# Convolution of a conditional residual layer: three rounded passes against one plain fp32 product, with other loads and another hand-over to the MLP

**Profiler page.** The page is one execution under the profiler, slowest core; times in us unless marked ns, Lnnn a source line. Parts: engine busy times, 40 slices in busy tenths (PEclk is TensorE's granted clock), DMA queues, the critical chain, the costliest instruction groups (busy, mean ns, idle before and its releaser), DMA issues.

```text
span 1112.4 us, 19314 instructions
## 1 busy us (share of the span) xinstructions
PE 1040.5 (94%) x6176; PEld 935.1 (84%) x6176; DVE 297.2 (27%) x550; ACT 441.7 (40%) x691; POOL 528.8 (48%) x334
## 2 busy tenths in 40 slices
PE   3577389999999999999999999999999999999997
PEld 3567368899998888889988999988898899889996
DVE  8576212222222222212222222222222122222222
ACT  7544143433344344433344333443444333443331
POOL 0587285444544454544554445545454445444441
PEclk9899789999999999999999999999999999999999
DMA  9687444343424242433333343424243333334320
GB/s 341 224 302 265 148 123 117 99 121 99 121 88 130 64 141 74 132 94 106 102 104 113 90 127 91 121 81 133 65 137 89 113 106 101 104 98 119 106 65 19
DMA packets 100921, 135.52 MB, mean 122 GB/s; under 512 B 26339, under 2 KB 59364, under 8 KB 100900
## 3 DMA queue, kind: packets, MB, share of 16 engines
q1 hardware_dynamic: 99380, 133.35, 39.9%
q10 hardware_dynamic: 1520, 1.92, 0.6%
HBM read 118.21 MB, written 16.99 MB: 122 GB/s over the span
## 4 chain that ended last, share of the span: by engine, by line
PE 93%; DVE 3%; issue 1%; ACT 1%; DMA 1%; SPq 0%; POOL 0%; DVEq 0%; ACTq 0%; POOLq 0%
PE ps L979 45%; PE ps L1021 25%; PE ps L989 7%; PE ps L948 6%; PE ps L1010 3%; PE ps L963 2%; PE ps L969 1%; DVE us_lo L787 1%; PE ps L1034 1%; PE ps L1033 1%; PE ps L997 1%; SPq L188 0%; PE ps L1002 0%; ACT wd_hi L483 0%; DVE xs L701 0%
## 5 line engine op out<-in xcount | busy, mean ns | idle before, releaser
L979 PE MATMUL ps<-wg_hi,x_hi 128*128 128x512 f32 (+2 forms) x768 | 296.6, 386 | 1.7 <-DVE x_lo L832 1.7
L979 PE MATMUL ps<-wg_lo,x_hi 128*128 128x512 f32 (+2 forms) x768 | 290.9, 379 | 0.0
L979 PE MATMUL ps<-wg_hi,x_lo 128*128 128x512 f32 (+2 forms) x768 | 290.7, 379 | 0.0
L444 POOL TENSOR_TENSOR bst<-braw,bst 128x1024 fp32r<-128x1024 f32 (+1 forms) x96 | 213.8, 2227 | 106.7 <-ACT bst L573 106.7
L589 ACT ACTIVATE at_hi<-ps 128x512 fp32r<-128x512 f32 (+1 forms) x96 | 54.1, 563 | 302.6 <-PE ps L1010 301.1
L979 PEld LDWEIGHTS ps<-wg_hi,x_lo 128*128 128x128 f32 x768 | 144.6, 188 | 25.6
L979 PEld LDWEIGHTS ps<-wg_hi,x_hi 128*128 128x128 f32 x768 | 144.9, 189 | 24.0 <-issue 2.1
L979 PEld LDWEIGHTS ps<-wg_lo,x_hi 128*128 128x128 f32 x768 | 145.0, 189 | 21.6
L1021 PE MATMUL ps<-wd_hi,at_hi 128*128 128x288 f32 (+1 forms) x704 | 155.3, 302 | 1.4 <-DVE at_lo L855 1.4
L1021 PE MATMUL ps<-wd_hi,at_lo 128*128 128x288 f32 (+1 forms) x704 | 150.9, 296 | 0.0
L1021 PE MATMUL ps<-wd_lo,at_hi 128*128 128x288 f32 (+1 forms) x704 | 150.3, 295 | 0.0
(11 more groups left out here) (142 smaller groups left out, 1275.4 us busy)
## 6 DMA issues: line engine op xcount, KB each, us to landing
braw<-in_tb SPq DMA_DIRECT2D x256, 128.0 KB, 2.7
braw<-in_tb SPq DMA_DIRECT2D x128, 96.0 KB, 2.4
adraw<-in_tad SPq DMA_DIRECT2D x128, 88.0 KB, 2.0
ur<-in_xT SPq DMA_DIRECT2D x16, 512.0 KB, 4.2
x1p<-yo SPq DMA_DIRECT2D x16, 512.0 KB, 3.3
x_raw<-x1p SPq DMA_DIRECT2D x32, 256.0 KB, 2.7
xb<-in_x SPq DMA_DIRECT2D x32, 256.0 KB, 2.9
agraw<-in_ta SPq DMA_DIRECT2D x128, 64.0 KB, 2.0
```

Source lines behind the costliest of these rows:

```text
L444: sub(v, b_from(p, q), v.bitcast(F32), ALU.subtract).then_inc(s["blo"], 1)
L979: last = mm(bank[:, 0:n], x3s[a][:, k, :], wgs[b][:, k, o:o + n], start=(k == 0 and a + b == 0), stop=False, skip_group_check=True)
```

**Timings so far.**

| what | value |
|---|---|
| time, median of 3 runs | 1116.83 us (1113.99 to 1116.93) |
| the profiled execution: its own time, its span | 1114.27 us, 1112.4 us |
| PE (TensorE) busy | 1040.5 us, 94% of the span |
| VectorE, ScalarE, GpSimd busy | 27%, 40%, 48% |
| convolution, first product to last | 39.9 to 122.9 us |
| first gate product of the MLP | 145.2 us |

**Task.**

```
x: (128, 32, 512) fp32          # batch B, channels C, time T
K[h, l] = 2 Re(sum_n Ct[h, n] exp(dtA[h, n] l))            # one filter per channel, 64 modes
y[b, h] = causal_conv(x[b, h], K[h]) + D[h] x[b, h]        # masked by length[b]
x = x + y
x = x + W1[cond[b]]^T x         # 32 x 32 mix of channels, 16 conditions
x = x + W2[cond[b]]^T x         # a second one with the same conditions
gate, up = x Wg^T + lora, x Wu^T + lora                    # 512 -> 1376, LoRA rank 16, table row idx[b]
x = x + (silu(gate) * up) Wd^T + lora                      # 1376 -> 512
```

**Patch.**

- The convolution multiplies x and the Toeplitz matrix as they are, in plain fp32, one pass; the rounded copies, the rests and the engine work on them are gone.
- All of x is kept on the chip for the convolution: 12 of its 16 pairs of channels are loaded at the start, interleaved with the gate and up weights, into memory that wd_hi and wd_raw later use; the other four follow behind the first Toeplitz loads. The Toeplitz matrices go round four slots of two channels.
- The down weights are loaded after the sixth pair of channels and rounded by ScalarE after channel 24; GpSimd makes the rests of nine weight parts, VectorE of two.
- The data of the first tile (its x, three of the LoRA tables and the first part of the fourth) is loaded during the convolution. Of the convolution's result, this tile's last four channels go straight from SBUF to the tile, the other 28 through DRAM.
- The meeting of all engines is gone; VectorE does the first tile's sum and rest.

```diff
         wg_hi, wg_raw, wg_lo = split_buffers("wg", [P, KT, KW])
-        wd_hi, wd_raw, wd_lo = split_buffers("wd", [P, FT, DW])
-
-        conv = ExitStack()
+        with ExitStack() as early:
+            ua = sbin(early)("ua", [P, NUW, 2, KT * B])
+        wd_hi = sbin(ctx)("wd_hi", [P, FT, DW], F32R)
+        with ExitStack() as early:
+            ub = sbin(early)("ub", [P, NUW, 2, KT * B])
+        with ExitStack() as raw_only:
+            wd_raw = sbin(raw_only)("wd_raw", [P, FT, DW])
+        wd_lo = sbin(ctx)("wd_lo", [P, FT, DW], F32R)
+
+        sb = sbin(ctx)
+        mk = sb("mk", [P, T])
+
+        prep = ExitStack()
+        sb = sbin(prep)
+        wms = sb("wms", [C, NCOND, 2, C])
+        w1s = sb("w1s", [C, NCOND, C])
+        w2s = sb("w2s", [C, NCOND, C])
+        prep.close()
+        sb = sbin(ctx)
+        brs = [sb("braw0", [P, 4 * 2 * P])]
+        bdraw = sb("bdraw", [P, T])
+        mask = sb("mask", [P, GB * RANK])
+        agraw = sb("agraw", [P, GB * WA])
+        adraw = sb("adraw", [P, GB * WAD])
+        x1_hi, xa, x1_lo = split_buffers("x1", [P, T])
+        x1s = [x1_hi, x1_lo]
+        xb = sb("xb", [P, T])
...
+        conv = ExitStack()
         sb = sbin(conv)
-        us = [sb("us_hi", [P, 4, KT * B], F32R), sb("us_lo", [P, 4, KT * B], F32R)]
-        ts_ = [sb("ts_hi", [P, 4, T], F32R), sb("ts_lo", [P, 4, T], F32R)]
-        yo = sb("yo", [P, 4, T])
-        tr = sb("tr", [P, 4, T])
-        ur = sb("ur", [P, 4, KT * B])
-        mk = sb("mk", [P, T])
+        tr = sb("tr", [P, NTP, 2, T])
+        yo = sb("yo", [P, 2, 2, T])
+        ux = sb("ux", [P, C // 2 - 2 * NUW, 2, KT * B])
...
-        def load_toeplitz(eng, h, p):
-
-            src = kpad[bass.ds(h, 2), 0:T] if not isinstance(h, int) else kpad[h:h + 2, 0:T]
+        def u_pair(q):
+            return (ub[:, q] if q < NUW else ua[:, q - NUW] if q < 2 * NUW else ux[:, q - 2 * NUW])
+
+        def load_toeplitz(eng, q):
+            src = kpad[2 * q:2 * q + 2, 0:T]
             src = bass.AP(src.tensor, src.offset, [[1, P], [P + T, 2], [1, T]])
-            eng.dma_start(tr[:, 2 * p:2 * p + 2, :], src).then_inc(s[f"tt{p}"], 16)
+            eng.dma_start(tr[:, q % NTP], src).then_inc(s[f"tt{q % NTP}"], 16)
+
+        def load_u(eng, q):
+            eng.dma_start(u_pair(q), xT[2 * q:2 * q + 2].rearrange("c p w -> p c w")).then_inc(s[f"u{q}"], 16)

         def entries(engine, i, which, count, lo, hi):
...
-            for p in range(2):
-                sp.dma_start(ur[:, 2 * p:2 * p + 2, :], xT[2 * p:2 * p + 2].rearrange("c p w -> p c w")
-                             ).then_inc(s[f"u{p}"], 16)
-            for n in range(NW - 1):
+            for n in range(2 * KT):
                 sp.dma_start(w_part(wg_raw, wd_raw, n), w_hbm(n)).then_inc(s[f"wl{n}"], 16)
+                load_u(sp, n)
+            for q in range(2 * KT, 2 * NUW):
+                load_u(sp, q)
...
+            sp.wait_ge(s["kout"], 32)
+            for q in range(NTP):
+                load_toeplitz(sp, q)
+            for q in range(2 * NUW, C // 2):
+                load_u(sp, q)
+            here = entries(SP, 0, 0, NA, 0, GB)
+            sp.dma_start(xb[:], x[0:TN, :]).then_inc(s["x0"], 16)
+            load_ag(0, here, True)
+            load_b(0, here, 0, 0)
+            load_ad(0, here, True)
+            load_bd(0, here, True)
+
+            def to_tile(c):
+                sp.dma_start(xa[c:P:C, :], yo[0:GB, c // 2 % 2, c % 2, :]).then_inc(s["x0"], 16)
+
+            def store_y(q):
+                sp.dma_start(x1p_bct[:, 2 * q:2 * q + 2, :], yo[:, q % 2]).then_inc(s[f"yst{q % 2}"], 16)
+
+            for q in range(C // 2 - 2):
+                sp.wait_ge(s["ev"], 2 * q + 2)
+                store_y(q)
+                if q + NTP < C // 2:
+                    load_toeplitz(sp, q + NTP)
+                if q == NUW - 1:
+                    for n in range(2 * KT, NW):
+                        sp.dma_start(w_part(wg_raw, wd_raw, n), w_hbm(n)).then_inc(s[f"wl{n}"], 16)
+
+            sp.wait_ge(s["ev"], C - 2)
+            store_y(C // 2 - 2)
+            to_tile(C - 4)
+            to_tile(C - 3)
+            sp.wait_ge(s["yst0"], 16 * (C // 4 - 1))
+            sp.wait_ge(s["yst1"], 16 * (C // 4 - 1))
+            for b in range(GB):
+                sp.dma_start(xa[b * C:b * C + C - 4, :], x1p[b * C:b * C + C - 4, :]).then_inc(s["x0"], 16)
+            sp.wait_ge(s["ev"], C)
+            to_tile(C - 2)
+            to_tile(C - 1)
+            store_y(C // 2 - 1)
+            sp.wait_ge(s["x0"], 16 * (5 + GB))
+            sp.wait_ge(s["yst0"], 16 * C // 4)
+            sp.wait_ge(s["yst1"], 16 * C // 4)
...
-            def lows(it):
-                for k in range(4):
-                    pool.wait_ge(s["thi"], it * 4 + k + 1)
-                    nc.gpsimd.tensor_tensor(ts_[1][:, k, :], tr[:, k, :], ts_[0][:, k, :].bitcast(F32),
-                                            ALU.subtract).then_inc(s[f"tsp{k}"], 1)
-
-            for it in range(C // 4):
-                lows(it)
-                if it < 6:
-                    w_low(it)
-            for k in range(4):
-                pool.wait_ge(s[f"tsp{k}"], C // 4)
-            pool.wait_ge(s["yst0"], 16 * C // 4)
-            pool.wait_ge(s["yst1"], 16 * C // 4)
-            pool.sem_inc(s["done"], 1)
-            pool.wait_ge(s["done"], 3)
+            pool.wait_ge(s["kf"], 1)
+            for n in (0, 1, 2, 3, 4, 5, 8, 9, 10):
+                w_low(n)
...
-            x_sum(0)
-            x1_low(0)
             ag_low(0)
-            w_low(9)
-            w_low(10)
+            ad_low(0, 0)
             b_low(0, 0, 0)
-            ad_low(0, 0)
...
-            for k in range(4):
-                act.wait_ge(s[f"u{k // 2}"], 16)
-                nc.scalar.activation(us[0][:, k, :], ur[:, k, :], ACT.Copy).then_inc(s["uhi"], 1)
             w_high((7,))
-            act.wait_ge(s["kout"], 32)
-            act.wait_ge(s["tst"], 16)
-            for p in range(2):
-                load_toeplitz(act, 2 * p, p)
-            act.dma_start(w_part(wg_raw, wd_raw, NW - 1), w_hbm(NW - 1)).then_inc(s[f"wl{NW - 1}"], 16)
-
-            w_high(range(8, NW - 1))
-
-            def highs(it, first):
-                for k in range(4):
-                    if not first:
-                        act.wait_ge(s[f"u{k // 2}"], it * 16 + 16)
-                        act.wait_ge(s[f"y{k}"], it)
-                        nc.scalar.activation(us[0][:, k, :], ur[:, k, :], ACT.Copy).then_inc(s["uhi"], 1)
-                    act.wait_ge(s[f"tt{k // 2}"], it * 16 + 16)
-                    nc.scalar.activation(ts_[0][:, k, :], tr[:, k, :], ACT.Copy).then_inc(s["thi"], 1)
-
-            highs(0, True)
-            w_high((NW - 1,))
-            with act.Fori(1, C // 4) as it:
-                highs(it, False)
-            for k in range(4):
-                act.wait_ge(s[f"y{k}"], C // 4)
-            act.sem_inc(s["done"], 1)
-            act.wait_ge(s["done"], 3)
+            act.wait_ge(s["y"], 4 * NUW)
+            w_high(range(8, NW))
...
+            ag_high(0, True)
+            ad_high(0, 0)
             x1_high(0)
-            ag_high(0, True)
+            act.wait_ge(s["y"], C)
+            act.wait_ge(s["yst0"], 16 * C // 4)
+            act.wait_ge(s["yst1"], 16 * C // 4)
             x3_copy(0, 0)
+            x3_high(0)
             act.wait_ge(s["msk"], 1)
             b_high(0, 0, 0)
-            x3_high(0)
-            ad_high(0, 0)
...
-            def evac(it, first):
-                def u_low(k):
-                    dve.wait_ge(s["uhi"], it * 4 + k + 1)
-                    V.tensor_tensor(us[1][:, k, :], ur[:, k, :], us[0][:, k, :].bitcast(F32),
-                                    ALU.subtract).then_inc(s[f"usp{k}"], 1)
...
-                    out_of_psum(0)
-                else:
-                    u_low(0)
-                    u_low(1)
-                    u_low(2)
-                    out_of_psum(0)
-                    u_low(3)
...
+            w_low(7)
...
+            for h in range(C):
+                q = h // 2
+                dve.wait_ge(s["y"], h + 1)
+                if q >= 2:
+                    dve.wait_ge(s[f"yst{q % 2}"], 16 * (q // 2))
+                V.tensor_tensor(yo[:, q % 2, h % 2, :], yp[h % 4], mk[:], ALU.mult).then_inc(s["ev"], 1)
...
+            dve.wait_ge(s["x0"], 16 * (5 + GB))
+            tt(xa[:], xa[:], xb[:], ALU.add).then_inc(s["xsum"], 1)
+            dve.wait_ge(s["x1hi"], 1)
+            tt(x1_lo[:], xa[:], x1_hi[:].bitcast(F32), ALU.subtract).then_inc(s["x1lo"], 1)
...
-            def conv_block(it, first):
-                for k in range(4):
-                    pe.wait_ge(s[f"usp{k}"], it + 1)
-                    pe.wait_ge(s[f"tsp{k}"], it + 1)
-                    if not first:
-                        pe.wait_ge(s[f"ev{k}"], it)
-                    for c in range(KT):
-                        for a, b in PASSES:
```

(121 more changed lines are left out.)

**Outcome.** The kernel now needs 1.5% less time.

The changed kernel takes 1100.55 us (median of 4 runs, 1099.33 to 1101.0), the kernel before 1116.88 us (4 runs, 1113.99 to 1117.55). The ratio is 0.9851, with a 95% interval of 0.9836 to 0.9867. The profiled execution of the changed kernel took 1099.33 us, with a span of 1097.5 us (before: 1112.4 us).

What follows compares the result with a forecast made beforehand. TensorE runs the MLP without a gap, so the first gate product's time (145.23 us) decides: 4 us lost in the start, 10 won in pace, 11 at the hand-over, 16 to 17 less: 1101 us, range 1092 to 1112.

Steps and rivals of the forecast that it cites:

- Hand-over: Last convolution evacuation to first gate product: 4.2 us instead of 13.8 to the first sum, then about 1 less; 11 won.
- Pace: Convolution's matmuls: plain fp32 at 2.2 us a channel, 70 us for 32, perhaps 3 more, against 83 us; 10 won.
- Start: Convolution's first product: about 12.5 MB queued ahead of the mix table, drained near 35 us; 44 us instead of 39.88, 4 lost.
- the condition that later first loads stall nothing: First MLP tile: late down weights and later first loads were assumed to cause no stall, put at nothing in the sum.
- The strongest way to the other side: Convolution: plain fp32 slower than transposes, 3.2 us a channel, 102 us in all, kernel about 1129 us; slower given 0.06.

**Why the prediction was right, and which of its terms were off.**

The prediction was 1101 us, 16 to 17 us less than before, from three terms: 4 us lost at the start of the convolution, 10 won in its pace, 11 won at the hand-over to the first tile. The changed kernel took 1100.55 us against 1116.88. By the two traces the terms are 6.6 lost, 10.75 won and 12.0 won; with a wait of 1.45 us in the first tile, which the sum put at nothing, they make 14.7 us, and the spans of the two profiled executions differ by 14.9. The late start and the new wait cost 4 us more than put, pace and hand-over gave 1.7 us more. (The medians lie 16.3 us apart, 1.4 more than the profiled executions: that of the kernel before, 1114.27 us, was among its shortest.) That the median came within half a us of 1101 is thus in part luck: the misses of the terms cancel in part, and the medians lie further apart than the two traces.

- **The main cause: waits taken off TensorE ahead of the first gate product of the MLP.** The MLP behind it takes the same time (967.2 us before, 968.4 after), so the gain is what the gate product gained, 145.23 to 129.10 us. A quarter of it, 4.15 us, is the earlier end of the convolution, pace less late start; three quarters, 12.0 us, are the shorter hand-over.
- **Hand-over: right, 12.0 us for 11.** The prediction put an evacuation, an issue and a landing in the place of store, meeting of the engines, index reads and load, and about 1 us to two steps that VectorE does instead of GpSimd. Between the last evacuation and the gate product 22.35 us passed before and 10.37 after. With the tile's x put back to one load behind the last store and the index reads, the first sum came 9.8 us later (131.63 us) and the kernel took 1108.69 us, half of the whole gain lost. The prediction's 4.2 us from the last evacuation to the first sum on the tile were 3.1, and the two steps gave 1.2 us (8.5 to 7.3 from that sum to the gate product).
- **Pace: right in size and in cause, 10.75 us for 10.** The prediction put plain fp32 at 2.2 us a channel, from transposes of 0.11 us for 128 columns; it ran at 2.17. Of the 3 us that it added for a slow first block and late Toeplitz loads 2.8 came: the first eight channels took 19.25 us, 1.9 more than at 2.17 us each, with a granted clock of 0.50 (1.2 GHz) in their first 2 us, and a gap of 0.92 us followed, which ends as the Toeplitz load of the fifth pair lands, 6.4 us after its issue at 60.15 us behind the first tile's loads. Plain fp32 is more work than the three passes (TensorE was busy for 71.3 us of the convolution, before for 66.5), and the time came out of idle time, which fell from 16.5 to 1.0 us; 12.4 of the 16.5 were waits for the rests of x, the part that rounding to fp32r leaves over. Three fp32r passes that need no rests took 1.94 us a channel, and the kernel with them 1096.39 us. Loading x in time was not it: with no loads of x behind the first four channels the old kernel still waited 13.1 us for rests of x and took 1112.29 us; what went there are the other 4.1 us of idle time, but for 0.3.
- **Why the rests were late.** First, by the order on VectorE: in the kernel before it makes the first rest of a block of four channels behind the last evacuation of the block ahead, and that waits for the block's last product. So TensorE waits at the boundary even where the rest takes 0.69 us, as at 49.74 us (1.38 us of idle time). Second, the rest takes longer at some boundaries: 0.69 us when VectorE works alone, and 1.74 to 1.82 us at three of the seven. At one of these it starts at 59.00 us, while GpSimd makes rests of the Toeplitz matrix from 57.70 to 60.19 us, and ends at 60.74. The timeline of the kernel before at these two boundaries (start in us, us, engine, line, operation, and in brackets the idle time before it and what ended that; x3 and x2 are several rests in a row):

```profile
49.14 0.69 DVE L794 TENSOR_TENSOR yo<-ps,mk 128x512 f32<-128x512 f32 x1 [1.22 <-PE ps L948]
49.74 1.89 DVE L787 TENSOR_TENSOR us_lo<-ur,us_hi 128x512 fp32r<-128x512 f32 x3
50.48 0.50 PE L948 MATMUL ps<-ts_hi,us_hi 128*128 128x512 f32 x1 [1.38 <-DVE us_lo L787]
...
57.70 2.49 POOL L407 TENSOR_TENSOR ts_lo<-tr,ts_hi 128x512 fp32r<-128x512 f32 x2
58.40 0.69 DVE L794 TENSOR_TENSOR yo<-ps,mk 128x512 f32<-128x512 f32 x1 [1.23 <-PE ps L948]
59.00 2.33 DVE L787 TENSOR_TENSOR us_lo<-ur,us_hi 128x512 fp32r<-128x512 f32 x2
...
60.79 0.50 PE L948 MATMUL ps<-ts_hi,us_hi 128*128 128x512 f32 x1 [2.43 <-DVE us_lo L787]
```

The Trainium skill's page "SBUF — State Buffer", section "SBUF: two separate sides", says that GpSimd work that reads SBUF and a VectorE operation with two inputs from SBUF take one pair of ports in turn, each for a whole instruction; by that rule one waits out the other, and the trace agrees: the rest ends 0.55 us after GpSimd's work, about its own 0.69. No run changed VectorE's order or took GpSimd's part away alone, so both stay the trace's reading.

- **Start: the term that was mis-sized, 6.6 us for 4.** The mechanism was the predicted one: the Toeplitz loads wait for the store of the mix table, which stands in the queue behind the gate and up weights and 12 pairs of x. The prediction had it drained near 35 us; the store landed at 37.26, 10.38 us after its issue. The 9.2 us from there to the first product were as put. The Trainium skill's page "DMA: Bandwidth & Descriptors", section "Queues, rings and completion order", has each DMA engine consume descriptors in ring order, and the store's 10.38 us agree with that. With only four pairs at the start the store landed in 2.04 us, the first product came at 37.37 us, and the kernel took 1095.33 us, 5.2 us less than the changed one: the early x costs more than it gives.
- **First tile: the condition that later first loads stall nothing failed, by 1.45 us in the profiled execution.** The part of the LoRA table that is still loaded behind the hand-over stands behind 7 us of index reads (SyncE's reads of the table rows to be loaded), and its last piece took 4.69 us to land. With this load moved ahead of the index reads TensorE's wait is gone and the rest of the kernel takes 967.4 us. But in the run with three passes and in the one with only four pairs of x at the start the load, behind the same reads, landed within 3.5 us, TensorE did not wait for it, and the rest of the kernel took 968.1 and 966.8 us. What the wait costs in the median stays open.
- **The strongest way to the other side** was plain fp32 at 3.2 us a channel. The rows of the transposes spoke against it, and it did not come.

What stays open: plain fp32 alone in the old kernel, with its old loads and its barrier, was not run; that dropping the rests won the pace rests on the waits that are gone and on the runs with three passes free of rests and without loads of x. Nor was the old kernel run with the first rest of a block made ahead of the last evacuation of the block before; that might have taken off a part of its 12.4 us of waits without plain fp32.

**What to carry to other kernels.**

A split into rounded passes that are cheaper on TensorE can lose to one plain fp32 product when other engines make the parts: here 4.8 us more TensorE work (71.3 - 66.5) removed 15.5 us of waiting (16.5 - 1.0). A load that is pulled forward must be read against all that stands behind it in its queue, above all a small transfer that others wait for; look at the landing time of that one. At a hand-over between stages, sum what stands between the last result and the first use (store, barrier, index reads, load): that sum is what a direct path can win.

**What the runs showed of the hardware that was not expected.**

- A plain fp32 product is two records, and a column of it cost 1.69 ns in the undisturbed stretch (52.05 us for 24 channels of 1280 columns), three fp32r passes over the same column 1.51 ns (23.22 us for 12 channels): plain fp32 cost an eighth more than three passes.
- With only four pairs of x loaded at the start, the DMA engines held 410 GB/s over 40 us of mixed loads, filter reads from DRAM and stores while TensorE was at work. A Toeplitz load of 512 KB took 4.3 to 12.5 us in that run from issue to landing, with a median of 7.6 us, and the ring of four pairs did not cover the longest, which stood behind the down weights; in the changed kernel, at 340 GB/s in the same 40 us, such loads took 4.1 to 11.5 us, with a median of 6.4, and TensorE waited for one of them behind the first, 0.92 us.
